# Unweighted neighbour sum: 12 of 25 spans by indirect DMA over the edge list, 13 by counted cells

## The edit

Spans 0 to 11 no longer go through cells. `STEPS` = 13 steps each do one counted span (12 to 24) and, in the first twelve, one listed span beside it. For a listed span, SP loads its slab of the edge list, 36 tiles of 128 edges; for each tile GpSimd fetches the 128 source rows from `far_table[2]` in DRAM (where each normalised block is now stored during hop 2), ScalarE copies the rows' high half, VectorE makes a 128 x 256 one-hot of the destinations (`listed_put`) and the low half (`listed_lo`), and TensorE multiplies the two (`apply_listed`, four products). The fetched rows have 4 buffers (`RING`), the halves and the one-hots 3 (`HALVED`). The 36 tiles are spread over the 49 cells of a step. The low halves of W1 are now made on GpSimd behind the fetches; the semaphores of the second norm are shared with the first norm's.

```diff
+LISTED = 12
+STEPS = NJ - LISTED
+HALVED = 3
...
+        list_rows = [words(work, D) for _ in range(RING)]
+        list_halves = [words(work_r, TWO) for _ in range(HALVED)]
+        list_put = [words(work_r, SPAN) for _ in range(HALVED)]
...
+        def listed_at(i):
+            return range(-(-i * BT // NT), -(-(i + 1) * BT // NT))
...
# GpSimd
+            def fetch_listed(k, q):
+                if is_past(k, q, LISTED):
+                    return
+                pool.wait_ge(list_in[q], 16 * (k + 1))
+                for t in range(BT):
+                    n = HALVES_BEFORE + listed_before(k, q) + t
+                    if not (is_first(k, q) and t < RING):
+                        pool.wait_ge(lo_made, n - RING + 1)
+                    pool.sem_inc(opened, 1)
+                    pool.indirect_dma_start(list_rows[t % RING], None, far_table[2],
+                                            bass.IndirectOffsetOnAxis(by_list[q][:, t, 0:1], 0)).then_inc(rows_in[t % RING], 16)
...
# ScalarE
+            def listed_hi(k, q, t):
+                n = listed_before(k, q) + t
+                act.wait_ge(rows_in[t % RING], listed_count(k, q, t))
+                if not (is_first(k, q) and t < HALVED):
+                    act.wait_ge(fetched_mm, FETCHES_BEFORE + n - HALVED + 1)
+                act.copy(list_halves[t % HALVED][:, 0:D], list_rows[t % RING]).then_inc(hi_made, 1)
...
+            def gin_step(k, q):
                 for i in range(NT):
                     keep_count(k, q, i)
...
+                    for t in listed_at(i):
+                        if t + 1 < BT and not is_past(k, q, LISTED):
+                            listed_hi(k, q, t + 1)
+                        elif t + 1 == BT and not is_past(*following(k, q), LISTED):
+                            listed_hi(*following(k, q), 0)
...
# VectorE
+            def listed_put(k, q, t):
+                n = listed_before(k, q) + t
+                if t == 0:
+                    dve.wait_ge(list_numbered, 2 * k + q + 1)
+                if not (is_first(k, q) and t < HALVED):
+                    dve.wait_ge(fetched_mm, FETCHES_BEFORE + n - HALVED + 1)
+                dve.tensor_scalar(list_put[t % HALVED], iota[:, :], list_dst[q][:, t:t + 1], None, ALU.is_equal).then_inc(put_w_made, 1)
...
                 for i in range(NT):
                     hots(k, q, i)
+                    for t in listed_at(i):
+                        to = (k, q, t + 1) if t + 1 < BT else (*following(k, q), 0)
+                        if not is_past(*to[0:2], LISTED):
+                            listed_put(*to)
+                            listed_lo(*to)
...
# TensorE
+            def apply_listed(k, q, t):
+                n = listed_before(k, q) + t
+                pe.wait_ge(lo_made, HALVES_BEFORE + n + 1)
+                pe.wait_ge(put_w_made, FETCHES_BEFORE + n + 1)
...
+                for a in range(DH):
+                    for x in range(2):
+                        mm = pe.matmul(bank(SUMS + 2 + a, SPAN), list_halves[t % HALVED][:, x * D + a * P:x * D + (a + 1) * P],
+                                       list_put[t % HALVED], start=(t == 0 and x == 0), stop=(t == BT - 1 and x == 1))
+                mm.then_inc(fetched_mm, 1)
...
+            def gin_step(k, q):
...
                 for i in range(NT):
                     build(k, q, i + 2)
+                    if not is_past(k, q, LISTED):
+                        for t in listed_at(i):
+                            apply_listed(k, q, t)
+                    if i == 18:
+                        add_own(SUMS, 1 if last else 2, 2 * n)
+                    if i == 34 and not last:
+                        add_own(SUMS + 2, 2, 2 * n + 1)
                     apply(k, q, i)
```

More of the change, by code:

```diff
@@ L68 @@
 assert NT % QUAD == 1 and NJ == 2 * (NT // 4) + 1 and NT % GRING == 0
+assert STEPS % 2 == 1 and STEPS == LISTED + 1 and BT % RING == 0 and BT % HALVED == 0
 assert NP == GROUP_AT[-1] and QUAD * NP % RING == 0 and QUAD * NQ % RING == 0 and GROUPS % 2 == 0
@@ L99, in over_quads, with over_steps @@
     step(NT // QUAD, 0)
+def over_steps(eng, step):
+    for q in range(2):
+        step(0, q)
+    with eng.Fori(1, STEPS // 2 - 1) as k:
+        for q in range(2):
+            step(k, q)
+    for n in range(STEPS - 3, STEPS):
+        step(n // 2, n % 2)
 def next_block(k, q):
@@ L285, in gnn @@
         count = [words(work_r, SPAN) for _ in range(GRING)]
+        by_list = [words(work, 3 * BT).bitcast(I32).rearrange("p (t c) -> p t c", c=3) for _ in range(2)]
+        list_dst = [words(work, BT) for _ in range(2)]
+        list_rows = [words(work, D) for _ in range(RING)]
+        list_halves = [words(work_r, TWO) for _ in range(HALVED)]
+        list_put = [words(work_r, SPAN) for _ in range(HALVED)]
         own_rows = words(work, TWO).rearrange("p (b d) -> p b d", d=D)
         own = words(work, TWO).rearrange("p (b d) -> p b d", d=D)
+        assert at[0] <= 8 * CW
         at = [0]
@@ L436, in gnn @@
         x1_made = sem("x1_made")
[L437 to L442, removed]
         nr_made = sem("nr_made")
@@ L452, in gnn @@
         own_added = sem("own_added")
+        list_in = [sem(f"list_in{k}") for k in range(2)]
+        list_numbered = sem("list_numbered")
+        nr_stored = sem("nr_stored")
         span_kept = sem("span_kept")
@@ L558, in bc_count, with listed_before, listed_count @@
             return 16 * (GROUPS // 2) * QUAD * k + 16 * ((h * NT + q) * (GROUPS // 2) + g // 2 + 1)
+        HALVES_BEFORE, FETCHES_BEFORE = 2 * NP * NT, 2 * NQ * NT
+        def listed_before(k, q):
+            return 2 * BT * k + BT * q
+        def listed_count(k, q, t):
+            s = t % RING
+            before_ = 2 * len(range(s, NT * NQ, RING))
+            return 32 * (BT // RING) * k + 16 * (before_ + (BT // RING) * q + t // RING + 1)
+        def listed_at(i):
+            return range(-(-i * BT // NT), -(-(i + 1) * BT // NT))
         def column(of, J, k, q):
@@ L619, in store_x1, with store_nr @@
                 sp.dma_start(x1_dram[bass.ds(b * P, P), :], x1_new[q % 2]).then_inc(x1_stored[q % 2], 16)
+            def store_nr(k, q):
+                b = block_no(k, q)
+                sp.wait_ge(nr_made, b + 1)
+                sp.dma_start(far_table[2][bass.ds(b * P, P), :],
+                             rows_b[:, bass.ds(b, 1), :].rearrange("p b d -> p (b d)")).then_inc(nr_stored, 16)
             def store_h1(k, q):
@@ L639, in hop2_block, with list_step @@
                     store_x1(*last_block(k, q))
+                if is_block(*last_block(*last_block(k, q))):
+                    store_nr(*last_block(*last_block(k, q)))
+            def list_step(k, q):
+                if is_past(k, q, LISTED):
+                    return
+                n = 2 * k + q
+                if not (isinstance(n, int) and n < 2):
+                    sp.wait_ge(fetched_mm, FETCHES_BEFORE + listed_before(k, q) - BT)
+                first = 0 if isinstance(n, int) and n == 0 else sp.value_load(starts_i[0:1, bass.ds(n - 1, 1)], min_val=0, max_val=E)
+                sp.dma_start(by_list[q], edges[bass.ds(first, SLAB), :].rearrange("(p t) c -> p t c", p=P)).then_inc(list_in[q], 16)
             sp.wait_ge(moved_mm, NJ)
@@ L654, in _ @@
                 store_x1(*quad(NT - 1))
+                store_nr(*quad(NT - 2))
+                store_nr(*quad(NT - 1))
             with sp.Else():
@@ L666, in _ @@
             sp.dma_start(w1_sb, W1.rearrange("(k p) m -> p k m", p=P)).then_inc(weights_in, 16)
+            with sp.If(near):
+                over_steps(sp, list_step)
+            with sp.Else():
+                sp.wait_ge(nr_made, NT)
             sp.wait_ge(summed, 1)
@@ L836, in split_low @@
                 pool.tensor_tensor(lo, raw[:, k, :], hi.bitcast(F32), ALU.subtract).then_inc(w_split, 1)
-            for k in range(K1):
-                split_low(w1_sb, w1_split, k, k)
+            def fetch_listed(k, q):
+                if is_past(k, q, LISTED):
+                    return
+                pool.wait_ge(list_in[q], 16 * (k + 1))
[6 more added lines that the diff above has]
+                                            bass.IndirectOffsetOnAxis(by_list[q][:, t, 0:1], 0)).then_inc(rows_in[t % RING], 16)
             with pool.If(near):
-                pool.wait_ge(built, CELLS)
+                pool.wait_ge(nr_stored, 16 * NT)
+                over_steps(pool, fetch_listed)
+                pool.wait_ge(built, STEPS * NT)
             with pool.Else():
@@ L849, in _ @@
                     pool.wait_ge(far_added, b + 1)
+            for k in range(K1):
+                split_low(w1_sb, w1_split, k, k)
             pool.wait_ge(summed, 1)
@@ L956, in root_mid @@
             def root_mid(k, q):
-                act.wait_ge(mid_var, block_no(k, q) + 1)
-                act.activation(msd[:, :], mve[:, :], ACT.Sqrt).then_inc(mid_std, 1)
+                act.wait_ge(ln_var, CHUNKS + block_no(k, q) + 1)
```

(113 more changed lines are left out.)

## The computation

```python
src, dst = src[argsort(dst)], dst[argsort(dst)]
h = relu(layernorm(x))
h1 = segment_sum(w[:, None] * (h @ W)[dst], src)     # hop 1
h2 = segment_sum(w[:, None] * h1[dst], src)          # hop 2
x = x + relu(hw[0] * h1 + hw[1] * h2 + h)
h = relu(layernorm(x))                               # 6250 x 256
agg = segment_sum(h[src], dst)                       # unweighted sum
z = (1 + eps) * h + agg                              # then four dense layers
```

## Baseline

| what | value |
|---|---|
| median of three runs | 3856.2 us |
| the profiled execution's own time; its span | 3849.02 us; 3847.5 us |
| mean granted TensorE clock | 0.957 of full speed |
| busy share of PE, DVE, ACT, POOL | 86%, 80%, 44%, 33% |
| first and last `apply` product (L1973) | start 2264.4 us and 3022.5 us |
| cells, `apply` products | 1225, 4900 |
| indirect fetches in the hops (L807, GpSimd) | 1078, mean 1041 ns each |

### Its profile

One profiled execution on the slowest core, in us unless ns is written; L12 is line 12 of the kernel. 1 busy time (PEld: TensorE's weight loads), 2 busy tenths in 40 slices (PEclk: granted clock), 3 DMA queues, 4 the chain that ended last, 5 costly groups with the idle time before them and its releaser, 6 DMA issues.

```text
span 3847.5 us, 87984 instructions
## 1 busy us (share of the span) xinstructions
PE 3299.3 (86%) x21251; PEld 2918.7 (76%) x21251; DVE 3084.9 (80%) x9086; ACT 1706.5 (44%) x3731; POOL 1261.5 (33%) x1197
## 2 busy tenths in 40 slices
PE   4565688888888878888888879999999869989989
PEld 3334478888788867877877869999999748878877
DVE  5899988888888899999999987777777555548766
ACT  3100033333333344444444456666666435547656
POOL 1113366666667656666666620000000010001000
PEclk9788899999999989999999989999999979999999
DMA  4100055555455545555555510000000002233213
GB/s 122 34 1 2 2 145 145 140 143 145 132 145 146 136 129 152 146 146 146 144 145 151 145 48 2 1 1 1 1 1 1 23 7 93 92 124 103 95 59 123
DMA packets 191903, 338.08 MB, mean 88 GB/s; under 512 B 32932, under 2 KB 130108, under 8 KB 191612
## 3 DMA queue, kind: packets, MB, share of 16 engines
q1 hardware_dynamic: 139868, 193.92, 16.9%
q0 software_dynamic: 51744, 141.36, 13.9%
HBM read 283.55 MB, written 51.62 MB: 87 GB/s over the span
## 4 chain that ended last, share of the span: by engine, by line
PE 59%; DVE 21%; issue 8%; DMA 7%; ACT 2%; DVEq 2%; POOL 1%; POOLq 0%; SPq 0%; ACTq 0%
PE ps L1973 15%; PE ps L1895 9%; PE ps L1916 7%; DMA work<-far_table,work 6%; PE ps L1946 5%; PE ps L1948 5%; PE ps L1947 5%; PE ps L1961 4%; DVE sum_b_h L1311 3%; PE ps L1908 3%; DVE work_r L1414 2%; PE ps L1909 2%; PE ps L2087 2%; DVE work L1406 1%; DVE sum_b L1275 1%
## 5 line engine op out<-in xcount | busy, mean ns | idle before, releaser
L807 POOL DMA_INDIRECT work<-far_table,work x1078 | 1121.7, 1041 | 636.6 <-PE ps L1916 384.5
L934 ACT ACTIVATE work_r<-ps,edge_buf 128x256 fp32r<-128x256 f32 x1372 | 650.0, 474 | 1030.4 <-PE ps L1895 1004.7
L1895 PE MATMUL ps<-big_r,work_r 128*128 128x256 f32 x5292 | 1063.1, 323 | 26.0 <-DVE work_r L1384 25.3
L1895 PEld LDWEIGHTS ps<-big_r,work_r 128*128 128x128 f32 x5292 | 809.6, 192 | 98.2 <-issue 28.5
L1916 PE MATMUL ps<-work 128*128 128x256 f32 x2156 | 670.4, 393 | 92.1 <-DMA work<-far_table,work 76.6
L1973 PE MATMUL ps<-work_r,big_r 128*128 128x256 f32 x4900 | 739.7, 303 | 0.0
L1973 PEld LDWEIGHTS ps<-work_r,big_r 128*128 128x128 f32 x4900 | 677.1, 194 | 0.2 <-ACT work_r L1016 0.2
L1414 DVE SCALAR_TENSOR_TENSOR work_r<-ps,edge_buf,work_r 128x256 fp32r<-128x256 f32 x1372 | 654.1, 477 | 10.3 <-ACT work_r L934 3.6
L1016 ACT CAST work_r<-ps 128x256 fp32r<-128x256 f32 x1225 | 456.1, 372 | 296.7 <-PE ps L1961 295.2
L1908 PE MATMUL ps<-work_r 128*128 128x256 f32 x1372 | 406.0, 296 | 112.4 <-DVE work_r L1414 112.2
L1569 DVE TENSOR_SCALAR work_h<-iota,edge_buf 128x128 bf16<-128x128 bf16 x1225 | 311.1, 254 | 185.1 <-PE ps L1961 132.3
(11 more groups left out here) (186 smaller groups left out, 4119.6 us busy)
## 6 DMA issues: line engine op xcount, KB each, us to landing
work<-dst_rows SPq DMA_DIRECT2D x196, 256.0 KB
work<-dst_rows SPq DMA_DIRECT2D x196, 192.0 KB
z_dram<-sum_b SPq DMA_DIRECT2D x24, 964.0 KB, 4.1
sum_b<-z_dram SPq DMA_DIRECT2D x24, 964.0 KB, 5.4
work<-far_table,work POOLq DMA_INDIRECT x1078
far_table<-sum_b SPq DMA_DIRECT2D x50, 128.0 KB, 2.6
w<-x SPq DMA_DIRECT2D x49, 128.0 KB, 2.3
x_dram<-w_hi SPq DMA_DIRECT2D x49, 128.0 KB
```

What stands on the lines that cost most here:

```text
L807: pool.indirect_dma_start(fetched[s], None, far_table[h], bass.IndirectOffsetOnAxis(row_i[q % 2][:, m:m + 1], 0)).then_inc(rows_in[s], 16)
L934: act.activation(msgs[s][:, 0:D], bank(s, D), ACT.Copy, scale=column(w_tab, BY_PE[p], k, q)).then_inc(hi_made, 1)
L1895: mm = pe.matmul(bank(s, D), pick[g % 2][b][:, j * P:(j + 1) * P], halves_r[:, 2 * J + b, x, :], start=(b, x) == of[0], stop=(b, x) == of[-1])
```

## Timing with the edit

Run time went up by 11.5%.

The kernel with the change took 4299.44 us (median of 4 runs, 4294.45 to 4308.17), the kernel before 3854.49 us on the same chip: a ratio of 1.1151, 95% interval [1.1122, 1.1181]. It is 445 us slower. The profiled execution has a span of 4300.8 us, against 3847.5 us before.

A forecast was written before the change was run, and what follows sets the result against it. TensorE and VectorE were taken as level at about 47 us a step, with three-buffer stalls raising it to 71.6; 12 x 71.6 + 29.5 = 890 us, 130 more than before, hence 3980 us, range 3850 to 4085.

The forecast's parts named there:

- The forecast's sum for one step: One counted and one listed span: TensorE 47.4 us, VectorE 47 us; with buffer stalls 69 + 2.4 us.
- The circle by the three buffers: List compare t+1 waits for tile t-2's products, which wait behind a count needing VectorE's earlier compares; 130 us more.
- 890 us for the whole stage: Unweighted sum with buffer stalls: twelve steps of 71.6 us plus 29.5 us for the last counted span.
- The stalls: VectorE's waits for list products in four cells with three tiles: 1.07 and 0.65 us.
- its 5.65: Time in us per four cells with three list tiles, stalls included, instead of 3.8.
- Fetches were called no limit: GpSimd's row fetches, 1.04 us each with four rows of buffers, should keep up with 1.9 us a tile.
- The rival: Engines slip apart, the circle never closes, TensorE bounds the stage at 598 us; kernel 3697 us; chance 0.19 faster by over 0.3%.

The follow-up runs named there:

- both edits: Against the changed kernel: ScalarE copies the high half ahead of the counts, and four buffers replace three for halves and list compares; 3827.12 us, ratio 0.9942 to the kernel before.

## Looking back

### Why the prediction was wrong, though its sign was right

The forecast was slower, by 130 us, to 3980 us with a range from 3850 to 4085 us; measured were 4299 us, slower by 445.

**The main cause, which the forecast did not have.** The change puts ScalarE's copy of a list tile's high half behind its copy of the newest cell's counts. Those counts need a product of TensorE, which needs two compares that VectorE has only just made; and VectorE cannot go on to the next cell before the high half is there, because the subtraction that makes the low half stands ahead of it. The three engines run in a circle and take turns. In the trace VectorE's subtraction waited 318.5 us for ScalarE; with ScalarE copying the high half first, and nothing else changed, it waited 10.0 us and the kernel took 3985.8 us, 138 us over the kernel before in place of 445. So the order of these two copies accounts for 307 of the 445 us.

**The step that failed.** The forecast's sum for one step (a counted and a listed span side by side) holds work and waits of VectorE and TensorE alone; ScalarE's copies, and the wait for them, stand in it at nothing, and it gives no reason. One could be that TensorE counts two cells ahead of the one that it applies, so that counts would be long there when ScalarE wants them. But two cells ahead of its own work is not ahead of VectorE: where TensorE waits for compares, it counts each cell the moment that VectorE has made it. Which of the two waits for the other had changed sides. The first line is from the stage before, from 2300 to 3000 us (who waited for whom, us in all, times, the longest), the second from the stage after, from 2400 to 3300 us:

```profile
DVE work_h L1569 <- PE ps L1961: 127.5, 550, 3.0
```

```profile
PE ps L2094 <- DVE work_h L1668: 274.5, 284, 2.6
```

Before, VectorE's compares waited for TensorE to use up the earlier ones; after, TensorE waited for VectorE's compares, 387.9 us over the whole stage.

The Trainium skill, in TensorE: Matmul & The Clock Gate (Architectural detail: the array is 16× 32×32, not 1× 128×128), states that the queues of ScalarE and VectorE are strictly first in, first out. The timeline of the changed kernel agrees: a high half was copied at 2802.88 us, right behind the counts copied at 2802.61 us, although VectorE's list compare, which waits for the same buffers to come free, had started at 2802.15 us.

**What held.** The circle by the three buffers was forecast as the main cause; it is real, and the second one. With the two copies exchanged, so that ScalarE's circle is open, the stage from its first to its last `apply` product took 888 us (2268.0 to 3155.6), where the forecast had 890 us for the whole stage by the buffers alone. The stalls fit: 1.07 and 0.65 us for every four cells are 253 us in twelve steps, and VectorE's list compare waited 231.3 us for products there. So close a fit of the total is in part luck: the forecast's work (3.71 us) and stalls (1.72 us) of four cells add up to 5.43 us and not to its 5.65, which would have given 857 us. A fourth buffer then took a further 159 us off. With ScalarE's circle in place the fourth buffer gave only 61 us, because the wait moved on to the next instruction: the subtraction waited 547.7 us in place of 318.5.

**The sizes.** The list compare was estimated at 0.39 us and the subtraction at 0.34 us from start to start; with the copies exchanged and four buffers, the timeline shows 0.39 or 0.36 and 0.34 or 0.35 us. Fetches were called no limit: in the changed kernel no wait for a fetched row is in the stage's list of waits, and where list tiles go fastest, with both edits, ScalarE waited 11.4 us for them in all.

**The other side.** The rival was 3697 us, had the engines slipped apart so far that the circle never closed and TensorE filled a stage of 598 us. Even with the copies exchanged and four buffers the stage takes 731 us from first to last `apply` product, and the kernel 3827 us. VectorE's subtraction still waits 127.9 us for ScalarE and TensorE 81.2 us for compares. Whether that is the same circle one cell wider was not tried.

**What stays open.** How much of the 445 us is the lower clock. For the same products TensorE was busy for 840 us at a mean granted clock of 0.85, and for 668 us at 0.97 with the copies exchanged and four buffers; how much of these 172 us lay on the circle was not separated. The low clock came with the waits: it went back up when only the order of copies and the number of buffers were changed.

### What to carry to other kernels

When work moves off the full engine, ask which engine will be the slowest then, and walk one whole turn through all engines, each in program order: an engine that "runs ahead" does so only as long as its feeder is faster. A copy whose input is ready early should stand ahead of one that waits for the newest product; here that order was worth 307 us. When a wait is removed and the time stays, look one instruction further on the same engine before calling the wait harmless.

### What the runs showed of the hardware

Behind one wait of TensorE of 2.59 us its granted clock stood at half. In the changed kernel VectorE makes the nodes' own terms (L1674, L1677) twice a step, between the subtraction of a list tile and the next cell's compares (L1667). L2094 is TensorE's next count, L2119 the list products, L1694 VectorE's next list compare; the timeline:

```profile
2701.63 0.72 PE L2119 MATMUL ps<-work_r 128*128 128x256 f32 x4
...
2704.84 0.69 DVE L1674 TENSOR_TENSOR work<-big_r 128x512 f32 x1
2705.67 0.65 DVE L1677 TENSOR_SCALAR work<-work,loop_n 128x256 f32<-128x256 f32 x2
2706.24 0.45 DVE L1667 TENSOR_SCALAR work_h<-iota,edge_buf 128x128 bf16<-128x128 bf16 x1
...
2706.81 0.40 PE L2094 MATMUL ps<-work_h 128*128 128x256 bf16 x1 [2.59 <-DVE work_h L1668]
2706.99 1.22 PE L2119 MATMUL ps<-work_r 128*128 128x256 f32 x4
...
2708.24 0.35 DVE L1694 TENSOR_SCALAR work_r<-iota,work 128x256 fp32r<-128x256 bf16 x1 [1.49 <-PE ps L2119]
```

TensorE stood 2.59 us. Windows of the same execution (from, to, length in us; busy us and instructions of PE, PEld, DVE, ACT, POOL; then the granted clock, DMA share, GB/s) show the granted clock before, in and after this wait:

```profile
2700.00:2704.00 4.00, 2.99 (x23) 2.67 (x23) 2.22 (x9) 1.26 (x4) 1.09 (x2) 1.00 0.25 68
2704.00:2706.70 2.70, 0.23 (x2) 0.02 (x1) 2.06 (x6) 0.46 (x2) 1.75 (x2) 0.96 0.16 49
2706.70:2712.00 5.30, 4.72 (x20) 4.20 (x21) 1.91 (x8) 1.15 (x3) 0.94 (x1) 0.50 0.16 43
```

The clock was 1.00 (2.4 GHz) before, and 0.50 (1.2 GHz) in the 5.3 us behind the wait, though TensorE was busy again for 4.72 of them. Four list products took 1.22 us there, against 0.72 us at 2701.63 us in the same trace, and the list compare at 2708.24 us had waited 1.49 us for just these products: what closes the circle by the buffers was slower exactly when VectorE stood waiting for it. The Trainium skill, in TensorE: Matmul & The Clock Gate (What's actually happening), names these two levels for an idle and a busy TensorE; the trace agrees with the levels, and here the lower one still stood while TensorE was working again.
